# Opening products ordered by pass, sums moved ahead of weight splits, and a last stage cut into pairs of sequences

## The diff under test

Four things change. At the start, the products of layer 0 for the first half run the two passes with the high weights for all four output blocks and then the pass with the low weights; the router's product moves behind the third block of features and the transposes of the logits behind the fourth, and there is one warm-up matmul fewer. In layer 2, VectorE forms u2 of tile 1 ahead of the weight split for tile 2, and u2 of tile 2 ahead of the weight split for tile 3. Down tiles 20 and 21 and all that follows them are worked by pairs of sequences (256 tokens), with layer 3's input product of the second half using f32 operands directly for two of its four blocks, where it was one. The outputs of the second half leave as six pieces that wait on additions by pair, two of them from ScalarE's queue. Declarations of semaphores and a few lines of context are left out of the diff.

```diff
-WARM_UP = 11
+WARM_UP = 10
...
+BANK_PAIR0 = (7, 7, 4, 4)
...
             for o in range(KD):
                 sp.wait_ge(early_added, o + 1)
                 sp.dma_start(out[:, o, half(0)], x_sum[:, o, half(0)]).then_inc(out_done, 16)
-            by_add = [o for o in LAST_ORDER if o not in X_IN_PSUM]
-            for o in LAST_ORDER:
-                if o in X_IN_PSUM:
-                    sp.wait_ge(x_copied, X_IN_PSUM.index(o) + 1)
-                else:
-                    sp.wait_ge(x_added, 6 * KD + by_add.index(o) + 1)
-                sp.dma_start(out[:, o, half(1)], x_sum[:, o, half(1)]).then_inc(out_done, 16)
-            sp.wait_ge(out_done, 2 * KD * 16)
+            def put(blocks, p):
+                sp.dma_start(out[:, blocks, own_pair(p)], x_sum[:, blocks, own_pair(p)]).then_inc(out_done, 16)
+            sp.wait_ge(last_added, 2)
+            put(slice(0, 2), 0)
+            sp.wait_ge(x_copied, 1)
+            put(slice(2, 3), 1)
+            sp.wait_ge(last_added, 3)
+            put(slice(0, 1), 1)
+            sp.wait_ge(last_added, 4)
+            put(slice(1, 2), 1)
+            sp.wait_ge(out_done, (KD + 6) * 16)
...
             for k in range(KD):
                 pe.wait_ge(x0_lo, k + 1)
+                pe.wait_ge(w0_hi, k + 1)
+                for o in range(KD):
+                    for c in range(2):
+                        nc.tensor.matmul(bank[BANK_OUT + o][:], w0v[:, 0, k, blk(o)], x_of(0, k)[c],
+                                         start=k == 0 and c == 0, stop=False, skip_group_check=True)
                 pe.wait_ge(w0_lo, k + 1)
                 for o in range(KD):
-                    base0(0, k, o)
-                if k == 1:
+                    nc.tensor.matmul(bank[BANK_OUT + o][:], w0v[:, 1, k, blk(o)], x_of(0, k)[0], start=False, stop=False,
+                                     skip_group_check=True)
+                if k == 2:
                     pe.wait_ge(x0_lo, KD)
                     pe.wait_ge(router_lo, 1)
                     logits(0)
-                elif k == 2:
-                    pe.wait_ge(const_in, 16)
-                    transpose_logits(0)
+            pe.wait_ge(const_in, 16)
+            transpose_logits(0)
             pe.wait_ge(a0_lo, 1)
...
             h_of(1, 1)
+            h_of(1, 2)
             transpose_logits(1)
-            h_of(1, 2)
...
-            def t7(k, exact):
-                for p in range(NP):
+            def down_quarter(p, o):
+                for m in (TILES - 2, TILES - 1):
+                    product(bank[BANK_DOWN[1][o]][:, pair(p)], dns[:, m % 3, 0, blk(o)], dns[:, m % 3, 1, blk(o)],
+                            actv[m % 3][:, 0, pair(p)], actv[m % 3][:, 1, pair(p)], False, False)
+            def adapter_quarter(p, o):
+                nc.tensor.matmul(bank[BANK_DOWN[1][o]][:, pair(p)], bdn_stack[:, NP + p, blk(o)], t_stack[:, 1, pair(p)],
+                                 start=False, stop=True, skip_group_check=True).then_inc(quarter_done, 1)
+            def t7_in_parts(p):
+                for k in range(2):
+                    pe.wait_ge(quarter_lo, 2 * p + k + 1)
                     a = a3_stack[:, k, NP + p].rearrange("p g n -> p (g n)")
-                    psum = bank[BANK_LAST_T[p]][:, pair(p)]
-                    if exact:
-                        last = nc.tensor.matmul(psum, a.bitcast(F32), x_sum[:, k, HT + p * PT:HT + (p + 1) * PT],
-                                                start=False, stop=True, skip_group_check=True)
-                        last.then_inc(t_done, 1)
-                    else:
-                        for c in range(2):
-                            nc.tensor.matmul(psum, a, x_split[7][:, c, k, pair(p)], start=k == 0 and c == 0, stop=False,
-                                             skip_group_check=True)
-            def last_blocks(o):
-                down_block(TILES - 2, o)
-                down_block(TILES - 1, o)
+                    for c in range(2):
+                        nc.tensor.matmul(bank[BANK_LAST_T[p]][:, pair(p)], a, x_split[7][:, c, k, pair(p)],
+                                         start=k == 0 and c == 0, stop=False, skip_group_check=True)
+            def t7_exact(p, k):
+                pe.wait_ge(quarter_added, KD * p + k + 1)
+                a = a3_stack[:, k, NP + p].rearrange("p g n -> p (g n)").bitcast(F32)
+                return nc.tensor.matmul(bank[BANK_LAST_T[p]][:, pair(p)], a, x_sum[:, k, own_pair(p)], start=False,
+                                        stop=k == KD - 1, skip_group_check=True)
             down_t(TILES - 2)
             down_t(TILES - 1)
             pe.wait_ge(dn_lo, TILES)
-            last_blocks(0)
-            last_blocks(1)
-            t_stacked(5)
-            down_adapter(1, 0)
-            down_adapter(1, 1)
-            last_blocks(2)
-            down_adapter(1, 2)
-            down_block(TILES - 2, 3)
+            for o in range(3):
+                down_quarter(0, o)
+            pe.wait_ge(t5_hi, 1)
+            pe.wait_ge(t5_lo, 1)
+            for o in range(3):
+                adapter_quarter(0, o)
+            down_quarter(0, 3)
+            adapter_quarter(0, 3)
+            pe.wait_ge(quarter_added, 1)
+            down_quarter(1, 0)
+            pe.wait_ge(t5_hi, 2)
+            pe.wait_ge(t5_lo, 2)
+            adapter_quarter(1, 0)
+            pe.wait_ge(quarter_added, 2)
+            down_quarter(1, 1)
+            adapter_quarter(1, 1)
             pe.wait_ge(early_added, KD)
-            pe.wait_ge(x_lo, KD * 4 + 1)
-            t7(0, False)
-            down_block(TILES - 1, 3)
-            down_adapter(1, 3)
-            pe.wait_ge(x_lo, KD * 4 + 3)
-            t7(1, False)
-            t7(2, False)
-            pe.wait_ge(x_added, added(5, 3))
-            t7(3, True)
+            t7_in_parts(0)
+            t7_exact(0, 2)
+            t7_exact(0, 3).then_inc(t7_done, 1)
+            down_quarter(1, 2)
+            adapter_quarter(1, 2)
+            down_quarter(1, 3)
+            adapter_quarter(1, 3)
+            t7_in_parts(1)
+            t7_exact(1, 2)
+            t7_exact(1, 3).then_inc(t7_done, 1)
+            pe.wait_ge(t7_hi, 1)
+            pe.wait_ge(t7_lo, 1)
+            for o in range(KD):
+                nc.tensor.matmul(bank[BANK_PAIR0[o]][:, pair(o % 2)], b3_stack[:, NP, blk(o)], t_stack[:, 1, pair(0)],
+                                 start=o % 2 == 0, stop=True, skip_group_check=True).then_inc(last_done, 1)
             for o in X_IN_PSUM:
-                nc.tensor.matmul(bank[BANK_DOWN[1][o]][:], ident, x_sum[:, o, half(1)], start=True, stop=False,
+                nc.tensor.matmul(bank[BANK_DOWN[1][o]][:, pair(1)], ident, x_sum[:, o, own_pair(1)], start=True, stop=False,
                                  skip_group_check=True)
-            for p in range(NP):
-                pe.wait_ge(t_hi, LAST_T + p)
-                pe.wait_ge(t_lo, LAST_T + p)
-                for o in LAST_ORDER:
-                    last = nc.tensor.matmul(bank[BANK_DOWN[1][o]][:, pair(p)], b3_stack[:, NP + p, blk(o)],
-                                            t_stack[:, 1, pair(p)], start=p == 0 and o not in X_IN_PSUM,
-                                            stop=p == NP - 1, skip_group_check=True)
-                    if p == NP - 1:
-                        last.then_inc(block_done, 1)
...
-            stack_t(5)
-            split_x(5, range(3))
             for p in range(NP):
-                sc.wait_ge(t_masked, LAST_T + p)
-                sc.wait_ge(block_done, 6 * KD)
-                hi(t_stack[:, 1, pair(p)], t_own[:, pair(p)]).then_inc(t_hi, 1)
+                sc.wait_ge(t5_masked, p + 1)
+                hi(t_stack[:, 1, pair(p)], t_own[:, pair(p)]).then_inc(t5_hi, 1)
+            def split_quarter(p, o):
+                sc.wait_ge(quarter_added, KD * p + o + 1)
+                hi(x_split[7][:, 0, o, pair(p)], x_sum[:, o, own_pair(p)]).then_inc(quarter_hi, 1)
+            def stack_t7(p):
+                sc.wait_ge(t7_masked, p + 1)
+                sc.wait_ge(quarter_done, KD * (p + 1))
+                hi(t_stack[:, 1, pair(p)], t_own[:, pair(p)]).then_inc(t7_hi, 1)
+            split_quarter(0, 0)
+            split_quarter(0, 1)
+            split_quarter(1, 0)
+            split_quarter(1, 1)
+            stack_t7(0)
+            stack_t7(1)
             for o in X_IN_PSUM:
-                sc.wait_ge(block_done, KD * 6 + LAST_ORDER.index(o) + 1)
-                nc.scalar.activation(x_sum[:, o, half(1)], bank[BANK_DOWN[1][o]][:], ACT.Copy).then_inc(x_copied, 1)
+                sc.wait_ge(last_done, KD + LAST_ORDER.index(o) + 1)
+                nc.scalar.activation(x_sum[:, o, own_pair(1)], bank[BANK_DOWN[1][o]][:, pair(1)],
+                                     ACT.Copy).then_inc(x_copied, 1)
+            sc.wait_ge(x_copied, 2)
+            sc.dma_start(out[:, 3, own_pair(1)], x_sum[:, 3, own_pair(1)]).then_inc(out_done, 16)
```

(109 more changed lines are left out.)

## The computation

```python
x = x + layer0(x)   # x W0^T + 2 * sum_e gate_e (x A_e^T) B_e^T, gates: softmax of the top 2 of 8 logits
x = x + layer1(x)   # x W1^T + b + 2 * (x A1[i]) B1[i]
x = x + layer2(x)   # gate, up = x Wg^T, x Wu^T, each + 0.5 * adapter;  act = silu(gate) * up
                    # act Wd^T + 0.5 * adapter            (1376 inner features, padded to 11 tiles of 128)
x = x + layer3(x)   # (x B3[i]^T) A3[i]^T : an adapter alone, rank 16
```

## Baseline

| what | before |
|---|---|
| median of the runs (lowest to highest) | 284.32 us (284.14 to 286.2) |
| the profiled execution | 284.6 us |
| its span | 282.9 us |
| TensorE matmul busy | 272.7 us (96%) |
| VectorE busy | 211.0 us (75%) |
| ScalarE busy | 135.7 us (48%) |
| GpSimd busy | 149.8 us (53%) |

### One profiled run, no edit

How to read it: one execution, slowest core, us unless ns; L and a number is a source line. 1 busy time by engine, 2 the same in 40 slices (tenths; PEclk the granted TensorE clock), 3 DMA queues, 4 the chain that set the end, 5 groups by cost and what they waited for, 6 DMA issues and landing times.

```text
span 282.9 us, 4213 instructions
## 1 busy us (share of the span) xinstructions
PE 272.7 (96%) x1333; PEld 226.6 (80%) x1333; DVE 211.0 (75%) x298; ACT 135.7 (48%) x201; POOL 149.8 (53%) x230
## 2 busy tenths in 40 slices
PE   5999999999999998999999999999999999999993
PEld 4776888888888877888888888888888888888881
DVE  2785897787999699998876887858559459655372
ACT  4753253436379463745555555535275345333232
POOL 0144798276200898798659443308799653444200
PEclk9999999999999999999999999999999999999998
DMA  6965842842025024455334333005962321424003
GB/s 159 391 199 160 204 120 79 222 130 73 2 70 167 0 76 109 139 160 148 92 94 127 112 85 116 3 0 134 240 185 76 111 77 37 111 62 162 0 0 148
DMA packets 18815, 32.41 MB, mean 115 GB/s; under 512 B 5354, under 2 KB 7018, under 8 KB 18410
## 3 DMA queue, kind: packets, MB, share of 16 engines
q1 hardware_dynamic: 17898, 30.65, 37.5%
q0 software_dynamic: 896, 1.51, 2.2%
HBM read 29.53 MB, written 4.85 MB: 121 GB/s over the span
## 4 chain that ended last, share of the span: by engine, by line
PE 57%; DVE 1%; ACT 0%; DVEq 0%; issue 0%
PE bank L425 16%; PE bank L424 16%; PE bank L426 16%; PE bank L436 4%; PE bank L443 4%; DVE x_sum L1147 1%; PE bank L804 1%; DVE xc L1076 0%; ACT xc L821 0%; PE bank L775 0%; PE bank L770 0%; PE bank L810 0%; DVEq L69 0%
## 5 line engine op out<-in xcount | busy, mean ns | idle before, releaser
L1516 POOL TENSOR_TENSOR s<-s,s 128x512 f32<-128x512 f32 x11 | 16.7, 1517 | 50.5 <-ACT s L925 50.5
L1442 POOL TENSOR_TENSOR wraw<-wraw 128x256 f32<-128x256 f32 x33 | 35.5, 1091 | 0.9
L424 PE MATMUL bank<-actv,dns 128*128 128x512 f32 x88 | 34.5, 392 | 0.0
L425 PE MATMUL bank<-actv,dns 128*128 128x512 f32 x88 | 34.5, 392 | 0.0
L426 PE MATMUL bank<-actv,dns 128*128 128x512 f32 x88 | 34.2, 389 | 0.0
L1076 DVE TENSOR_TENSOR dns<-dn_raw,dns 128x512 fp32r<-128x512 f32 x22 | 15.8, 720 | 21.0 <-ACT dns L821 20.9
L821 ACT ACTIVATE dns<-dn_raw 128x512 fp32r<-128x512 f32 x22 | 13.8, 628 | 29.9 <-PE bank L426 22.6
L1076 DVE TENSOR_TENSOR ws<-wraw,ws 128x1792 fp32r<-128x1792 f32 x11 | 24.7, 2247 | 2.3 <-ACT ws L821 2.3
L1490 POOL CAST adn<-adn_raw 128x64 fp32r<-128x64 f32 x22 | 8.9, 403 | 25.4 <-PE bank L436 25.4
L821 ACT ACTIVATE ws<-wraw 128x1792 fp32r<-128x1792 f32 x11 | 18.7, 1697 | 4.9 <-POOL wraw L1442 3.2
L1492 POOL CAST adn<-adn_raw 128x64 fp32r<-128x64 f32 x44 | 20.9, 502 | 0.0
(11 more groups left out here) (189 smaller groups left out, 758.7 us busy)
## 6 DMA issues: line engine op xcount, KB each, us to landing
wraw<-in_w SPq DMA_DIRECT2D x22, 256.0 KB, 2.9
gs_raw<-b_tiles SPq DMA_DIRECT2D x44, 128.0 KB, 2.7
dn_raw<-in_w SPq DMA_DIRECT2D x22, 256.0 KB, 2.7
x_sum<-in_xt SPq DMA_DIRECT2D x8, 256.0 KB, 6.6
out_t<-x_sum SPq DMA_DIRECT2D x8, 256.0 KB, 2.4
b_tiles<-in_l2b SPq DMA_DIRECT2D x8, 176.0 KB
w_raw<-in_w SPq DMA_DIRECT2D x4, 256.0 KB, 6.5
w_raw<-in_w SPq DMA_DIRECT2D x1, 1024.0 KB, 8.9
```

What stands on the lines that cost most here:

```text
L424: nc.tensor.matmul(psum, w_hi_, x_hi_, start=start, stop=False, skip_group_check=True)
L425: nc.tensor.matmul(psum, w_hi_, x_lo_, start=False, stop=False, skip_group_check=True)
L1442: return nc.gpsimd.tensor_tensor(out_, a, b, ALU.subtract)
L1516: nc.gpsimd.tensor_tensor(s5, s5, s7, ALU.add).then_inc(s57_done, 1)
```

## Measured

About level: a run takes 0.36% more time than it did.

The changed kernel took 285.29 us (median of 20 runs, 284.57 to 287.6), the kernel before 284.25 us (median of 20, 283.2 to 286.2). The ratio is 1.0036, interval 1.002 to 1.0052: slower by 0.36%, about 1.0 us.

A forecast was written before the change was run, and what follows sets the result against it. The prediction took TensorE (96% busy) to bound the kernel, so only its waits count. Start +0.4, layer 2 +0.4 and tail -0.4 us gave 284.7 us, range 283.0 to 285.7.

The forecast's parts named there:

- The terms for the start and for layer 2: Layer 0's passes with later logits, and layer 2's u2 moved ahead of the weight splits: +0.4 us predicted for each.
- the term for the tail: Last down tiles and what follows, by pairs: last addition to end at about 278.6 instead of 278.99, -0.4 us.
- The 0.5 us that the prediction took back: Start: removing TensorE's later wait for the second half's logits was to give back about 0.5 us.
- one term for both tiles: Layer 2: the u2 waits, together about 1.9 us, become waits for the split, about 0.4 us longer in all.
- The second f32 block: Tail, layer 3's input product: a second block with f32 operands was to add about 0.4 us of TensorE.
- The rival of the prediction: Layer 2: moved splits finish in time and 1.9 us of waits are saved, giving 282.4 us; no separate chance stated.

## Afterwards

### Why the prediction held in its range, and where its terms were off

**The outcome.** 284.7 us was predicted, 0.4 above the kernel before; 285.29 us was measured, ratio 1.0036, so the change cost 1.0 us and not 0.4. The time lies in the stated range of 283.0 to 285.7, whose upper end is 0.4 us away. The terms for the start and for layer 2 were both too small, and the term for the tail about right. The main cause is the late ranking of the first half's logits in layer 0. With the new start alone the kernel took 285.1 us beside 284.26 (ratio 1.0043); with the same passes but the router product and the transposes at their old places it took 284.0 us. The same move back in the changed kernel gave 284.61 us beside 284.27 (ratio 1.0014), in another series of runs. The second loss is the early u2 of tile 1, alone 285.43 us beside 284.21. The new tail gives a part back.

**The start: right in mechanism, too small.** The prediction said that the transposes of the logits move behind twelve more passes, that TensorE then waits for the gates, and that the net is +0.4 us. The wait is there: 1.60 us with the new start alone. Ranking began at 20.11 and the gates' transposes came at 25.30, where about 20.2 and 25.4 were predicted. What was mis-sized is what they were compared with, one execution of the kernel before. In it ScalarE's cast of the first weights began at 6.04, the first product at 7.53 and the gates' transposes at 24.46. In the traces of five variants that keep the old start, the cast began at 4.99 to 5.43, the first product at 6.49 to 6.93 and the transposes at 23.86 to 24.45. Against the middle of these, 24.20, the late gates cost 1.1 us.

The 0.5 us that the prediction took back, for the wait at the second half's logits, was also of that one execution, which waited 0.40 us there. From the gates' transposes to the input of layer 1's adapter it took 22.36 us, the five variants 22.02 to 22.06, and three kernels with the new order at this place 21.91 to 21.99. So the move gives back 0.1 us. The first product of layer 1's adapter input shows the net:

| start | first product | input of layer 1's adapter |
|---|---|---|
| old, the kernel before | 7.53 | 46.82 |
| old, five variants | 6.49 to 6.93 | 45.89 to 46.48 |
| by passes, logits early (two) | 6.09, 6.37 | 45.99, 46.13 |
| by passes, logits late (two) | 5.90, 6.58 | 48.72, 47.29 |

The start costs about 1 us, measured as 0.84 in the median and 1.2 by the ratio, where 0.4 was predicted. By passes the first product comes earlier, 6.2 us in the median of four traces for 6.7 of the five variants, but of this 0.5 us only 0.2 is left at layer 1 where the logits are early. In the changed kernel's own trace TensorE waited 1.28 us for the second block of weights, and short gaps around the second half's gates added 0.6 us; both are of its longest run and are not in the trace of the new start alone.

**Layer 2: one wait turned into another, but the two moves differ.** The prediction had the waits for u2 (0.48 and 0.85 us, 1.9 us with the restarts) come back as waits for the split, +0.4 us in one term for both tiles. Together they measured +0.74 us (ratio 1.0024). Only tile 1's move loses (ratio 1.0036). There the product that u2 needs has not ended: VectorE idles 2.37 us, where it idled 1.13 us before, and split and all later work come later. Tile 2's move has u2's product ready and no idle ahead of it, and gave 283.74 us to 284.21 (ratio 0.999, which includes no change). The traces add up. Counted in us from the last adapter products of tile 1 that do not need u2:

| order of u2 | to the first product of tile 3 | to the adapter input of the last down tile |
|---|---|---|
| as before (four traces) | 13.2 | 165.8 to 165.9 |
| tile 2 early | 12.3 | 165.4 |
| tile 1 early | 13.9 | 166.4 |
| both early, clock at full (one trace) | 13.5 | 166.1 |
| both early, lower clock behind the wait (two traces) | 14.7 | 167.3, 167.6 |

So both moves cost 0.3 us where the clock stays, and 1.4 to 1.7 us where it falls. The prediction did see that u2 of tile 1 must wait until about 97.5, a microsecond after the split began before. The step that failed is the one that put both tiles in one term and had no lower clock in it.

A reading of mine in between failed too, that the next product waits for a split it needs only a part of. With the low parts formed in three pieces the first wait fell to 0.75 us, but the kernel took 287.17 us: the pieces took 4.38 us where one instruction took 2.0 to 3.15, and a wait of 1.97 us arose for a copy on ScalarE at a later product group.

**The clock: not in the prediction.** In some executions TensorE drops to its lower level after the wait for the split. With u2 of both tiles early and nothing else changed, it waited 1.81 us and from 1.5 us later eight steps took 0.43 instead of 0.23 us; five of 12 such runs had a mean granted clock of 0.991 to 0.993 and a median of 285.61 us, the other seven 284.65. Of 12 runs with tile 1's move alone, five had a mean granted clock of 0.991 to 0.993, with a median of 285.95 us; the other seven had a median of 284.35. In the changed kernel it was 4 of 20 runs, 286.8 us to 285.2. In 69 runs of the kernel before beside the experiments and in 42 of the four variants that keep tile 1's old order, none was under 0.995. So the runs with the slower clock make most of what tile 1's move loses when it stands alone, and little of the changed kernel's median. In the traces the slower clock comes together with the longer wait, 1.8 us where it was 0.68, so the share of each is not separated. The Trainium skill, page TensorE: Matmul & The Clock Gate, section HAM oscillation — how this bites in real kernels, says that waits between bursts of products can bring the clock down to half and that the next burst starts slow; the granted clock of 0.50 behind the 1.82 us wait agrees with the half. The slow start does not show: the first steps behind the waits of 1.82 and 1.81 us still ran at full speed, and the clock fell 0.6 and 1.5 us later.

**The tail: right in size, by another path.** The prediction had the last addition end 0.4 us earlier. The tail alone took 283.51 us to 284.26, ratio 0.9984 (0.9966 to 1.0001). From the last tile's adapter input to the end of the span, three traces with the new tail have 17.4 to 17.5 us and seven with the old one 17.9 to 18.0, so 0.45 us is gained. But only 0.15 us of it lies before the end of the last addition (13.84 us for 13.99); the other 0.3 us lies behind it, where the outputs now leave in smaller pieces (not tested by itself), and the prediction had no term for that. The second f32 block was put at 0.4 us of TensorE. Two f32 blocks of a pair took 0.68 us from start to next start and two blocks in parts 0.48, so one more f32 block costs 0.1 us for each pair, 0.2 in all. That the first pair's work hides behind the second's products was not taken apart.

**The rival of the prediction.** It had the split in time and 1.9 us of waits come back. That did not happen for tile 1. For tile 2 the wait went, with 0.9 us gained at the first product of tile 3, of which 0.4 was left at the last down tile.

### What to carry to other kernels

A product that opens a long chain on other engines (logits, ranking, gates) goes as early as its operands allow: twelve passes later cost a wait of 1.6 us that an earlier first product did not repay. On an engine that is nearly saturated, an operation may be moved ahead only if its inputs are ready there; otherwise the engine idles in front of it, and everything behind pays. Before a start is credited with time saved, compare several executions: the landing of the first weights moved the first product by up to a microsecond in the same code, and a wait of 0.40 us stood in one of six executions.

### What the runs showed of the hardware that was not expected

The same weight split (128x1792) took 3.15 us in two traces and 2.01 to 2.02 us in two others, with the same neighbours. What differs is by how much GpSimd's addition began ahead. Where it began 0.02 to 0.03 us ahead of the split, it took 1.29 us and the split 3.15; where they began within 0.01 us of each other, the addition took 3.15 to 3.17 us and the split 2.0. The long split brought the wait of 1.8 us and the lower clock, the short one a wait of 0.68 us and no lower clock. The Trainium skill, page GPSIMD Engine Reference, section 1. Specifications, says that GpSimd shares its interfaces to the on-chip memory with VectorE and contends with instructions that have two inputs there; the split is such an instruction, and the traces agree. That this decides which executions are slow is argued from four traces and was not isolated, and spans on GpSimd are rough.

Not every wait is followed by the lower clock: behind the waits of 1.60 and 1.61 us at the gates, early in the kernel, and behind 0.68 and 1.18 us in layer 2, the steps kept 0.23 us. The waits of 1.81, 1.82 and 1.97 us in layer 2 were each followed by it. Where the border lies stays open.
